# A recurrent (Mamba-like) block: LayerNorm on ScalarE, RMS norms split over VectorE and ScalarE, another copy of C

**Profiler page.** One profiled execution on the slowest core, in us unless ns is written; L12 is line 12 of the kernel. 1 busy time (PEld: TensorE's weight loads), 2 busy tenths in 40 slices (PEclk: granted clock), 3 DMA queues, 4 the chain that ended last, 5 costly groups with the idle time before them and its releaser, 6 DMA issues.

```text
span 1261.9 us, 16603 instructions
## 1 busy us (share of the span) xinstructions
PE 1092.6 (87%) x5072; PEld 772.9 (61%) x5072; DVE 1097.4 (87%) x1313; ACT 686.8 (54%) x1072; POOL 976.5 (77%) x506
## 2 busy tenths in 40 slices
PE   5989886779958997988995999897997799999977
PEld 4767664555637775574664787565555678655444
DVE  5488799997779999999797999999887899989895
ACT  3668454764484744466356664456538475545440
POOL 3699998897698887677768897667866889866872
PEclk9989997899979998999996999899998799999988
DMA  3246562332333453343221445334123244334510
GB/s 120 84 152 207 173 211 83 130 129 76 125 134 104 164 200 127 116 139 120 75 103 45 167 170 186 120 118 157 55 73 110 84 142 173 104 119 161 179 59 34
DMA packets 46439, 158.60 MB, mean 126 GB/s; under 512 B 5291, under 2 KB 5547, under 8 KB 37388
## 3 DMA queue, kind: packets, MB, share of 16 engines
q1 hardware_dynamic: 45296, 156.91, 36.0%
q10 hardware_dynamic: 1052, 0.59, 0.2%
HBM read 133.23 MB, written 24.25 MB: 125 GB/s over the span
## 4 chain that ended last, share of the span: by engine, by line
PE 42%; DVE 22%; POOL 16%; issue 16%; ACT 3%; DVEq 1%; DMA 0%; POOLq 0%; SPq 0%; ACTq 0%
PE pj L1006 11%; DVE sb_h L945 9%; PE hT L1276 9%; POOL sb_dBu L688 8%; PE pj L1193 7%; PE pj L1226 6%; DVE sb_yT L868 5%; PE pj L1254 3%; DVE sb_un L782 3%; POOL sb_yT L665 2%; PE pj L1294 2%; PE pj L1011 2%; POOL sb_delta L646 2%; POOL sb_v L652 2%; POOL sb_w_sp L635 2%
## 5 line engine op out<-in xcount | busy, mean ns | idle before, releaser
L688 POOL TENSOR_TENSOR sb_dBu<-sb_v,sb_bb 128x1024 f32<-128x1024 f32 x256 | 608.4, 2387 | 78.1 <-DVE sb_h L945 73.1
L945 DVE TENSOR_TENSOR_SCAN sb_h<-dA,sb_dBu 128x512 f32<-128x512 f32 x512 | 595.9, 1204 | 56.1 <-ACT dA L513 32.2
L513 ACT ACTIVATE dA<-sb_delta,sb_apar 128x512 f32<-128x512 f32 x512 | 348.4, 690 | 308.5 <-DVE sb_h L945 306.7
L1276 PE MATMUL hT<-sb_ident,sb_h 128*128 128x128 f32 x2048 | 300.1, 289 | 105.1 <-DVE sb_yT L868 83.6
L1006 PE MATMUL pj<-sb_x_hi,sb_w_sp 128*128 128x512 f32 x1208 | 348.6, 412 | 35.0 <-DVE sb_un L782 16.5
L1276 PEld LDWEIGHTS hT<-sb_ident,sb_h 128*128 128x128 f32 x2048 | 248.8, 148 | 197.0 <-DVE sb_yT L868 69.4
L868 DVE SCALAR_TENSOR_TENSOR sb_yT<-hT,sb_cs,sb_yT 128x512 f32<-128x512 f32 x357 | 252.1, 733 | 59.1 <-PE hT L1276 59.1
L1006 PEld LDWEIGHTS pj<-sb_x_hi,sb_w_sp 128*128 128x128 f32 x1208 | 223.0, 194 | 104.7 <-issue 26.6
L665 POOL TENSOR_TENSOR sb_yT<-sb_yT,sb_part 128x512 f32<-128x512 f32 x119 | 153.8, 1293 | 102.5 <-ACT sb_part L600 102.3
L600 ACT ACTIVATE sb_part<-hT,sb_cs_act 128x512 f32<-128x512 f32 x119 | 81.4, 684 | 173.7 <-PE hT L1276 173.6
L1006 PE MATMUL pj<-sb_x_lo,sb_w_sp 128*128 128x512 f32 x604 | 168.6, 402 | 0.0
(11 more groups left out here) (118 smaller groups left out, 828.1 us busy)
## 6 DMA issues: line engine op xcount, KB each, us to landing
sb_w_sp<-w_cache SPq DMA_DIRECT2D x51, 1024.0 KB, 4.8
sb_ring<-w_ring SPq DMA_DIRECT2D x71, 512.0 KB, 3.4
sb_bb<-b_rows SPq DMA_DIRECT2D x128, 256.0 KB, 3.6
w_cache<-sb_w_sp SPq DMA_DIRECT2D x19, 1024.0 KB, 4.8
sb_xio<-x SPq DMA_DIRECT2D x7, 1024.0 KB, 7.0
out<-sb_xio SPq DMA_DIRECT2D x3, 1024.0 KB, 7.0
sb_xio<-x SPq DMA_DIRECT2D x4, 256.0 KB, 3.4
out<-sb_xio SPq DMA_DIRECT2D x4, 256.0 KB, 2.0
```

Of the source, the lines that this page charges most:

```text
L513: nc.scalar.activation(dA[g % 2][:, :], delta[:, j, :], ACT.Exp, scale=apar[:, j, n:n + 1]).then_inc(dA_done, 1)
L688: nc.gpsimd.tensor_tensor(dBu[:, dbu_buffer(s), :, :], v[:, j:j + 2, :], bb[:, i % B_RING, :].unsqueeze(1).to_broadcast([P, 2, T]), ALU.mu ...
L945: nc.vector.tensor_tensor_scan(h[:, i % 2, 2 * part + e, :], dA[g % 2][:, :], dBu[:, dbu_buffer(s), e, :], 0.0, ALU.mult, ALU.add).then_in ...
L1276: done = nc.tensor.transpose(hT[c % H_BANKS][:, j * P:(j + 1) * P], h[:, i % 2, j, c * P:(c + 1) * P], ident[:, :])
```

**Timings so far.**

| What | Value |
|---|---|
| Median of 3 runs | 1264.57 us |
| Profiled execution | 1263.68 us, its span 1261.9 us |
| Mean granted TensorE clock | 0.934 of full speed |
| Busy: TensorE, VectorE, ScalarE, GpSimd | 87%, 87%, 54%, 77% |
| Chain that ended last | PE 42%, DVE 22%, POOL 16%, issue 16%, ACT 3% |
| ScalarE's decays (L513) waiting for VectorE's scans | 306.7 us |
| TensorE's state transposes (L1276) waiting for VectorE (L868) | 83.6 us |
| ScalarE, 128x512 activation with a scale per row (L546) | 710 ns each |
| ScalarE, small activations of the squares (L437, L438) | 223 to 298 ns each |
| VectorE, four LayerNorm tiles at the start, in the chain | 6.00 us |
| GpSimd, the small power of the LayerNorm (L626) | 1,018 ns in the steady part |
| TensorE, six matmuls of L1226 around 622 us | 2.74 us |
| TensorE, four matmuls of L1006 around 484 us | 1.17 us |
| ScalarE idle before its state eviction (L600) at 633.85 us | 4.09 us |

**Computes.**

```python
# x: 4 sequences x 512 steps x H=512; D=1024, N=16, R=32, K=4, I=1376
xn = _layernorm(x)                                  # no weights
proj = xn @ W_in.T
u, gate = jnp.split(proj, 2, axis=-1)
u = _silu(causal_depthwise_conv(u, conv_w) + conv_b)
dt, Bm, Cm = jnp.split(u @ Wx.T, [R, R + N], axis=-1)
dt, Bm, Cm = _rmsnorm(dt, dt_ln_w), _rmsnorm(Bm, b_ln_w), _rmsnorm(Cm, c_ln_w)
delta = softplus(dt @ Wdt.T + dt_bias)
state = exp(delta * A) * state + (delta * u) * B    # along the 512 steps
y = (state * C).sum(n) + u * D_param
s = (y * _silu(gate)) @ W_out.T
g = _silu((_silu(xn @ w_gate.T) * (xn @ w_up.T)) @ w_down.T)
out = x + s * g
```

**Patch.** LayerNorm is applied by ScalarE, as an activation with the reciprocal deviation as scale and minus mean times that as bias; GpSimd computes the bias by one more small multiplication. The statistics move one slot up on VectorE, and GpSimd's part one slot down. The norms' weights are multiplied in by VectorE straight from PSUM, in place of ScalarE's plain copy and of VectorE's two multiplications by them; the factors of the RMS norms are applied by ScalarE, as eight small activations. ScalarE makes its tile of C by four small activations, and VectorE copies that tile with a reduction over an axis of length one.

```diff
@@
-        rstd = sb("rstd", [P, 2, TC])
+        rstd = sb("rstd", [P, 3, TC])
@@
-        nm_done = sem("nm_done")
+        sw_done = sem("sw_done")
@@
...
 
+            def ln_apply(c, t):
+
+                if t == 0:
+                    act.wait_ge(ln_rstd, 2 * c + 2)
+                nc.scalar.activation(xio[:, t, :], xio[:, t, :], ACT.Identity, bias=rstd[:, 2, t:t + 1],
+                                     scale=rstd[:, 1, t:t + 1]).then_inc(xn_done, 1)
+
             def round_w(slot, buf):
@@
...
             def copy_squares(t, p_ssm):
-                nc.scalar.copy(ssm[:, t, :], p_ssm)
                 nc.scalar.activation(nrm[:, t, 0:R], p_ssm[:, :, 0:R], ACT.Square)
...
                 act.wait_ge(ssm_ps, c + 1)
-                act.wait_ge(cs_done, c)
-                act.wait_ge(csa_done, c)
                 copy_squares(slice(0, TC), pj[3][:, 0:TC * F].rearrange("p (c f) -> p c f", f=F))
+
+            def apply_rms(c):
+
+                act.wait_ge(rms_done, c + 1)
+                act.wait_ge(sw_done, c + TC)
+                for t in range(TC):
+                    nc.scalar.activation(nrm[:, t, 0:R], ssm[:, t, 0:R], ACT.Copy, scale=ms[:, 2, t, 0:1])
+                    scaled = nc.scalar.activation(nrm[:, t, G:G + N], ssm[:, t, R:R + N], ACT.Copy, scale=ms[:, 2, t, 1:2])
+                scaled.then_inc(nrm_done, 1)
+
+            def take_c(c):
+
+                act.wait_ge(ev_done, c * len(OFF))
+                for t in range(TC):
+                    taken = nc.scalar.activation(cs_act[:, t, :], ssm[:, t, R + N:F], ACT.Copy, scale=ms[:, 2, t, 2:3])
+                taken.then_inc(csa_done, 1)
+                act.wait_ge(csa_done, c + 1)
 
@@
...
 
+            for t in range(TC):
+                ln_apply(0, t)
             for p in range(HI_RING):
@@
...
             gate_tanh(0, 0, pj[0])
+            apply_rms(0)
             nc.scalar.preload_act_table_set("natural_log_exp_and_others")
@@
...
 
-            act.wait_ge(nrm_done, 2)
-            nc.scalar.copy(cs_act[:, :, :], nrm[:, :, G + N:FN]).then_inc(csa_done, 1)
-            act.wait_ge(csa_done, 1)
+            take_c(0)
 
@@
...
                         gate_tanh(b, j, pj[(S_GATE1 + j - JH) % 3])
+                    if s in (S_XT, S_XT + 1) and not last:
+                        for t in (0, 1) if s == S_XT else (2, 3):
+                            ln_apply(b + 1, t)
                     if s in (S_XT + 3, S_XT + 5) and not last:
@@
...
                         squares(b + 1)
+                    if s == S_DTT + 2:
+                        apply_rms(b + 1)
                     if s == S_DTT + 4:
@@
...
                     if s == 1 and not first:
-                        act.wait_ge(nrm_done, (b + 1) * 2)
-                        act.wait_ge(ev_done, b * len(OFF))
-                        nc.scalar.copy(cs_act[:, :, :], nrm[:, :, G + N:FN]).then_inc(csa_done, 1)
-                        act.wait_ge(csa_done, b + 1)
+                        act.wait_ge(cs_done, b)
+                        take_c(b)
                     if s in HI_AT and first:
@@
...
                 nc.gpsimd.tensor_tensor(rstd[:, 1, :], rstd[:, 0, :], half[:, 0:TC], ALU.pow).then_inc(ln_rstd, 1)
+                pool.wait_ge(ln_rstd, 2 * c + 1)
+                nc.gpsimd.tensor_tensor(rstd[:, 2, :], mv[:, 0, :], rstd[:, 1, :], ALU.mult).then_inc(ln_rstd, 1)
 
@@
...
                         inputs(b, 3)
-                    if s == 24 and not last:
+                    if s == 25 and not last:
                         power_ln(b + 1)
@@
...
                 dve.wait_ge(ln_aggr, c * 6 + 3)
-                nc.vector.tensor_scalar(mv[:, 0, :], mv[:, 0, :], 0.5, None, ALU.mult).then_inc(ln_aggr, 1)
+                nc.vector.tensor_scalar(mv[:, 0, :], mv[:, 0, :], -0.5, None, ALU.mult).then_inc(ln_aggr, 1)
                 nc.vector.tensor_tensor(mv[:, 1, :], mv[:, 1, :], mv[:, 1, :], ALU.mult).then_inc(ln_aggr, 1)
...
                                                op0=ALU.mult, op1=ALU.add).then_inc(ln_var, 1)
-
-            def ln_apply(c, t):
-                if t == 0:
-                    dve.wait_ge(ln_rstd, c + 1)
-                nc.vector.tensor_scalar(xio[:, t, :], xio[:, t, :], mv[:, 0, t:t + 1], rstd[:, 1, t:t + 1],
-                                        ALU.subtract, ALU.mult).then_inc(xn_done, 1)
 
@@
...
 
+            def weigh(t, p_ssm):
+
+                nc.vector.tensor_tensor(ssm[:, t, :], p_ssm, lnw[:, :].unsqueeze(1).to_broadcast([P, t.stop - t.start, F]),
+                                        ALU.mult).then_inc(sw_done, 1)
+
             def rms_squares(c):
@@
...
 
-            def rms_apply(c):
-                dve.wait_ge(rms_done, c + 1)
-                nc.vector.tensor_tensor(ssm[:, :, 0:R], ssm[:, :, 0:R], ms[:, 2, :, 0:1].to_broadcast([P, TC, R]),
-                                        ALU.mult).then_inc(nm_done, 1)
-                bc = ssm[:, :, R:F].rearrange("p c (g n) -> p c g n", n=N)
-                nc.vector.tensor_tensor(bc, bc, ms[:, 2, :, 1:3].unsqueeze(3).to_broadcast([P, TC, 2, N]),
-                                        ALU.mult).then_inc(nm_done, 1)
-                dve.wait_ge(nm_done, (c + 1) * 2)
-                w = lnw[:, :].unsqueeze(1)
-                nc.vector.tensor_tensor(nrm[:, :, 0:R], ssm[:, :, 0:R], w[:, :, 0:R].to_broadcast([P, TC, R]),
-                                        ALU.mult).then_inc(nrm_done, 1)
-                nc.vector.tensor_tensor(nrm[:, :, G:FN], ssm[:, :, R:F], w[:, :, R:F].to_broadcast([P, TC, 2 * N]),
-                                        ALU.mult).then_inc(nrm_done, 1)
-
             def hand_c(c):
-                dve.wait_ge(nrm_done, (c + 1) * 2)
-                nc.vector.tensor_copy(cs[:, :, :], nrm[:, :, G + N:FN]).then_inc(cs_done, 1)
+                dve.wait_ge(csa_done, c + 1)
+                nc.vector.tensor_reduce(cs[:, :, :], cs_act[:, :, :].unsqueeze(3), AX.X, ALU.add).then_inc(cs_done, 1)
 
@@
...
             ln_variance(0)
-            for t in range(TC):
-                ln_apply(0, t)
             dve.wait_ge(const_in, N_CONST)
@@
...
             rms_squares(0)
-            rms_apply(0)
-            hand_c(0)
+            for t in range(TC):
+                weigh(slice(t, t + 1), first_ssm_bank[t][:, 0:F].unsqueeze(1))
             for j in range(JH):
...
                     step.then_inc(del_done, 1)
+            hand_c(0)
             for j in range(2):
@@
...
                                 ln_stats(b + 1, t)
-                        if s == 23:
+                        if s == 22:
                             ln_variance(b + 1)
-                        if s in (25, 26):
-                            for t in (0, 1) if s == 25 else (2, 3):
-                                ln_apply(b + 1, t)
                         if s in (S_XT + 3, S_XT + 5):
@@
...
                         rms_squares(b + 1)
-                    if s == S_DTT + 1:
-                        rms_apply(b + 1)
+                        weigh(slice(0, TC), pj[3][:, 0:TC * F].rearrange("p (c f) -> p c f", f=F))
                     j = s - S_GATE0 - 4
@@
...
             def transpose_dt(c, bank):
-                pe.wait_ge(nrm_done, (c + 1) * 2)
+                pe.wait_ge(nrm_done, c + 1)
+                pe.wait_ge(sw_done, c + TC)
                 for t in range(TC):
```

**After the run.** New time over old: 0.9836, so faster.

The changed kernel takes 1242.97 us in the median of 4 runs (1240.08 to 1248.43), the kernel before 1264.43 us (1263.86 to 1265.15): a ratio of 0.9836, 95% interval 0.9815 to 0.9858, or about 21 us less. (Differences from the kernel before are given from here on by the ratio, since its own runs spread: in a later series its median was 1264.85 us and its range 1260.60 to 1266.36.) The profiled execution took 1244.6 us.

What follows compares the result with a forecast made beforehand. The prediction took a ring of waits around a never-resting VectorE to bound the kernel. Three passages at 9.5 us (28.5 us) and 2 us at the start made 30 us, less 5 for new waits: 1,240 us, range 1,228 to 1,253.

Steps and rivals of the forecast that it cites:

- The direction: Whole kernel: faster with chance 0.93, within 0.2% 0.03, slower 0.04.
- the mechanism: Ring of waits around VectorE, which never rests: TensorE's transposes wait for its additions, ScalarE for its scans; side jobs cost extra.
- the four terms: LayerNorm 5 us, RMS norms 3.5 and copy of C 1 in each of three passages, start 2: sum 30 us.
- an allowance of 5 us: Whole kernel: 5 us taken off the summed 30 us for waits that turn up elsewhere.
- LayerNorm, counted as 5 us in each of three passages: Steady part: of 7 us VectorE loses in two slots, 5 gained; ScalarE's four activations (2.8 us) precede its state eviction.
- RMS norms, counted as 3.5 us in each of three passages: TensorE waits 2.10 us, then six matmuls take 4.47 us instead of 2.74; ScalarE is idle, so about 3.5 us return.
- The copy of C: VectorE, each of three passages: copy shrinks from 1.6 to some 0.3 us, giving about 1 us.
- The start before the first scans: Four LayerNorm tiles, 6.00 us, become 2.8 us plus a GpSimd operation of about 1 us: 2 us gained.
- The slower outcome: ScalarE's about 22 us of new work all delays scans, half of 30 us returns: 1,271 us; chance of slower 0.04.

**Why the prediction was right, and which of its terms were not.**

The kernel takes 1242.97 us, and 1246.95 us when measured again. Both lie in the range that was given (1,228 to 1,253 us), 3 and 7 us above the 1,240 us named. The direction held, and so did the mechanism as far as it went: VectorE's side jobs cost far more than their size, and TensorE and ScalarE stand behind VectorE. Why these jobs were so dear the prediction did not say; it took their durations from the rows. That the number came so near is in part luck: the four terms fell short of their sum by 11 us, an allowance of 5 us happened to be taken off, and two LayerNorm passages that gave more than was counted made up for part of one that gave nothing.

The main cause of the 21 us is that VectorE's LayerNorm tiles had spent most of their time waiting for GpSimd, not working, and that TensorE had stood behind them. Of the 16 tiles, twelve ended 0.28 to 0.29 us after the end of a GpSimd instruction. With the LayerNorm left on VectorE, at the same slots, and only written in a form that reads its second input from PSUM, each of the twelve tiles after the start took 740 to 749 ns instead of 533 to 2,594, and the kernel took 1252.6 us instead of 1264.85: 12.3 us by the medians, 10.4 us by the ratio, 0.9918. Moving the LayerNorm to ScalarE (with the slots of the statistics) gave 13.5 us by the ratio when done alone; the RMS norms and C alone gave 4.4 us. For these two the wait for GpSimd is read from the traces and was not tried by itself.

Point by point:

- LayerNorm, counted as 5 us in each of three passages, one per sequence that prepares the next. In two of them it gave 6.7 us: the 7 us that VectorE lost came back nearly whole, as ScalarE's four activations (803 ns each) fitted into its idle time, and TensorE's granted clock stayed at 1.00 instead of 0.92 in that stretch, so that its matmuls took 3.2 us less; how much of the gain is the clock's alone was not tried. In the first passage of the three it gave nothing, and this was the step that failed: I took three passages for equal and did not ask what the moved statistics would meet. Their first addition, of four columns, fell among GpSimd instructions that followed each other without a gap and took 6.37 us, about what ScalarE's LayerNorm gave back behind it. With the statistics back at their old slots the addition took 172 ns, the passage gained 5.1 us and the kernel took 1238.93 us.
- RMS norms, counted as 3.5 us in each of three passages. Two gave 3.8 us, the first none. I had read one passage and multiplied by three. In the first passage of the kernel before, the multiplication for B and C had taken 278 ns, not 2,446 and 2,440 as in the next two: it began just after a GpSimd instruction had ended, and there was hardly a wait there that could come back. The mean of 1,362 ns hid this.
- The copy of C, counted as 1 us in each passage. The work itself shrank as meant: the old copy took 2,004 to 2,196 ns in the three cases in which GpSimd was running and 194 ns in the one in which it was not; the reduction took 220 ns in all four, beside a running GpSimd instruction each time. After it (slot 2 of the 64 of a sequence) the scans were 1.7 to 2.0 us further ahead, but by slot 12 nearly all of that was given back. TensorE's last pause in the third sequence (5.11 us) ended at 683.83 us, before the copy began at 684.56; from there to 712 us TensorE never stood still. In the changed kernel that pause ended 8.6 us earlier, as far ahead as the scans at slot 0 (8.5) and at slot 12 (8.4): the copy's gain lay behind TensorE's pause and never reached TensorE. That TensorE's pace is what takes it back is read from the trace and was not tried.
- The start before the first scans, counted as 2 us gained. It lost 1.9 us. The LayerNorm's share was right (1.9 us earlier when changed alone). But VectorE now waited 1.93 us for ScalarE's tile of C with the first gates behind it, and TensorE, which needs those gates, stood 5.36 us instead of 3.21. With VectorE taking C after the gates the scans came 3.4 us earlier, 1242.28 us against 1246.95 on the same chip.
- The 5 us that I took off for new waits: the terms summed to 30.5 us (given as 30), and the spans of the two profiled executions differ by 19.1 us. The shortfall of 11 us is about 2 us of the LayerNorm, 3 of the RMS norms, 3 of C and 4 of the start. Only the long addition and the start are new waits; the rest are gains counted where there was nothing, or nothing lasting, to win. The allowance was right in kind and too small.
- The slower outcome, ScalarE's new work delaying the scans, did not come: ScalarE was busy 17.8 us more, but VectorE's scans waited 34.5 us for decays, against 32.2 before.

**What to carry to other kernels.**

A VectorE instruction whose mean is several times that of others of its size is worth looking up one by one in the timeline: if it ends when a GpSimd instruction ends, another form (one input in PSUM, or, for a copy, a reduction over an axis of one) or ScalarE can win more than its work. Here the form with one input in PSUM took 744 ns where the old one took up to 2,594. The same wait strikes instructions of four columns, so moving one by a slot can cost several microseconds; here it cost 6.37. Before multiplying a passage's gain by the number of passages, look at the instruction in each of them.

**What the runs showed that I had not expected.**

A VectorE instruction can stand through several GpSimd instructions that come back to back: 6.37, 6.33, 6.30 and 6.31 us for four columns in four different runs, each time until GpSimd had nothing left to run. In the other passages of the changed kernel the same addition took about 0.3 us, and there too it ended when GpSimd had nothing left to run: it had only begun shortly before that (at 472.61 us, GpSimd's last instruction ending at 472.93). What decides whether VectorE gets in between two GpSimd instructions, as a LayerNorm tile did at about 485 us in the kernel before, stays open. GpSimd itself was slowed little: 4.91 us for the two multiplications beside the waiting tiles, against 4.74 us for two beside the PSUM form.
